# Embedding tower: low parts made in halves, transposes of gathered rows placed later, one block compared by tensor_scalar, and another last chunk

## The diff under test

The low part of a table is made in two instructions, one for each half of the blocks, each right before the one-hots of that half, and TensorE waits for each half by itself. A half is now four consecutive blocks, the last of which is ScalarE's. From the third table to the twelfth, one of VectorE's six blocks is compared by tensor_scalar, with the row number as a scalar in SBUF. The groups 1 to 3 of transposes come one half of a table later, the groups 7 and 8 two halves earlier, and group 9 ahead of the first fill; one group fewer stands between the third chunk's flips and rings. In the last chunk, the second layer's bias is put into its bank by a matmul with the identity, so VectorE adds none; the tiles are copied in three pieces, and the first layer's first output waits for each.

```diff
 ORDER = (
-    "wwgwwgwwgwwgwwwwgwwgwwgwwwwgwwowwoog"
-    "ffffpvvgrffffpTgvv1rgvv2Tffffp1gggr2gTffffp1r2T12"
+    "wwgwwwgwwgwwgwwwgwwgwwgwwgwwwwogwwoog"
+    "ffffpvvgrffffpTgvv1rgvv2Tffffp1ggr2gTffffp1r2T12"
 )
...
-    HALVES = [list(range(h * DVE_BLOCKS // 2, (h + 1) * DVE_BLOCKS // 2)) + [DVE_BLOCKS + h] for h in range(2)]
+    HALVES = [list(range(h * BLOCKS // 2, (h + 1) * BLOCKS // 2)) for h in range(2)]
...
         def mlp_bank(c, i):
-            return turned_ps[i] if c == CHUNKS - 1 else mlp_ps[i]
+            return turned_ps[1 - i] if c == CHUNKS - 1 else mlp_ps[i]
...
-            return mlp_bank(c, 0)[:, HALF:2 * HALF, :].rearrange("p a b -> p (a b)")
+            return mlp_ps[c == CHUNKS - 1][:, HALF:2 * HALF, :].rearrange("p a b -> p (a b)")
...
+                    if part is table_hi:
+                        pe.wait_ge(hi_made, source(k) + 1)
+                    else:
+                        pe.wait_ge(lo_made, 2 * source(k) + h + 1)
...
-                    wait_turns(pe, len(turns) - 1)
+                    wait_turn(pe, len(turns) - 2)
+                    nc.tensor.matmul(h2_ps(c), ident[:], b2_sb[:], start=True, stop=False)
                 pe.wait_ge(tiles_copied, c + 1)
                 for t in range(T1):
                     for k in range(KT):
+                        if c == CHUNKS - 1 and t == 0 and k > 0:
+                            pe.wait_ge(tiles_copied, c + 1 + k)
...
-                nc.vector.tensor_tensor(z_sb[:], h2_ps(c), b2_sb[:], ALU.add).then_inc(biased, 1)
-                dve.wait_ge(biased, c + 1)
-                nc.vector.scalar_tensor_tensor(z_sb[:], z_sb[:], 0.0, w3_sb[:], ALU.max, ALU.mult,
+                z = h2_ps(c)
+                if c < CHUNKS - 1:
+                    nc.vector.tensor_tensor(z_sb[:], z, b2_sb[:], ALU.add).then_inc(biased, 1)
+                    dve.wait_ge(biased, c + 1)
+                    z = z_sb[:]
+                nc.vector.scalar_tensor_tensor(z_sb[:], z, 0.0, w3_sb[:], ALU.max, ALU.mult,
...
-            def rest(k):
+            def rest(k, h):
...
+                of = slice(HALVES[h][0] * P, (HALVES[h][-1] + 1) * P)
+                nc.vector.tensor_tensor(table_lo[:, k % PARTBUFS, of], table_sb[:, k % TABLEBUFS, of],
+                                        table_hi[:, k % PARTBUFS, of].bitcast(F32), ALU.subtract).then_inc(lo_made, 1)
...
+                if h == 1 and k < WHOLE:
+
+                    b = blocks.pop()
+                    shape[1] -= 1
+                    nc.vector.tensor_scalar(onehot[:, k % PARTBUFS, b, 0:high - low], ids_wide[:, source(k) % TABLEBUFS, low:high],
+                                            row_no[:, b:b + 1], None, ALU.is_equal)
...
-                    if h == 0:
-                        rest(k)
+                    rest(k, h)
                     onehots(k, h)
...
+                for k in range(KT):
+                    nc.scalar.copy(packed_t[0:PAIRS, k, c * P:(c + 1) * P], ps[0:PAIRS, k, :]).then_inc(tiles_copied, 1)
```

More of the change, by code:

```diff
@@ L104, in dlrm_tower_kernel @@
     ACT_BLOCKS = 2
-    DVE_BLOCKS = BLOCKS - ACT_BLOCKS
-    HALVES = [list(range(h * DVE_BLOCKS // 2, (h + 1) * DVE_BLOCKS // 2)) + [DVE_BLOCKS + h] for h in range(2)]
-    assert ACT_BLOCKS == 2 and DVE_BLOCKS % 2 == 0
+    HALVES = [list(range(h * BLOCKS // 2, (h + 1) * BLOCKS // 2)) for h in range(2)]
+    assert ACT_BLOCKS == 2 and BLOCKS % 2 == 0
     plan = []
@@ L136, in dlrm_tower_kernel @@
     bank_at = [n % (WIDE_BANKS if n <= LAST_WHOLE else 2) for n in range(len(turns))]
+    assert turns[-1][0] == "tiles" and bank_at[-2:] == [1, 0]
     with ExitStack() as ctx:
@@ L201, in h2_ps @@
         def h2_ps(c):
-            return mlp_bank(c, 0)[:, HALF:2 * HALF, :].rearrange("p a b -> p (a b)")
-        y_ps = mlp_ps[1][0:CHUNKS, 2, :]
+            return mlp_ps[c == CHUNKS - 1][:, HALF:2 * HALF, :].rearrange("p a b -> p (a b)")
+        y_ps = mlp_ps[1][0:CHUNKS, 0, :]
         id_banks = [mlp_ps[1]] + turn_banks[WIDE_BANKS - 2 * FIRST + 1:]
@@ L295, in _ @@
                 if k >= TABLEBUFS:
-                    sp.wait_ge(lo_made, k - TABLEBUFS + 1)
+                    sp.wait_ge(lo_made, 2 * (k - TABLEBUFS + 1))
                     sp.wait_ge(dve_onehot, 2 * (k - TABLEBUFS + 1))
@@ L352, in whole @@
                 ps = turn_bank(turn_at["whole", k])
-                for part, made in ((table_hi, hi_made), (table_lo, lo_made)):
-                    pe.wait_ge(made, source(k) + 1)
+                for part in (table_hi, table_lo):
+                    if part is table_hi:
+                        pe.wait_ge(hi_made, source(k) + 1)
+                    else:
+                        pe.wait_ge(lo_made, 2 * source(k) + h + 1)
                     for b in HALVES[h]:
                         if part is table_hi:
-                            if b < DVE_BLOCKS:
+                            if b != HALVES[h][-1]:
                                 pe.wait_ge(dve_onehot, 2 * k + h + 1)
@@ L428, in layer2_ @@
                         pe.wait_ge(act_h1, HALF * c + t - HALF + 1)
-                    last = nc.tensor.matmul(h2_ps(c), h1_sb[:, t, :], w2_sb[:, t, :], start=(t == 0), stop=(t == T1 - 1))
+                    last = nc.tensor.matmul(h2_ps(c), h1_sb[:, t, :], w2_sb[:, t, :], start=(t == 0 and c < CHUNKS - 1), stop=(t == T1 - 1))
                 last.then_inc(layer2, 1)
@@ L515, in rest @@
                 wait(dve, product_done, 2 * (k - PARTBUFS + 1))
-                nc.vector.tensor_tensor(table_lo[:, k % PARTBUFS, :], table_sb[:, k % TABLEBUFS, :],
-                                        table_hi[:, k % PARTBUFS, :].bitcast(F32), ALU.subtract).then_inc(lo_made, 1)
+                of = slice(HALVES[h][0] * P, (HALVES[h][-1] + 1) * P)
+                nc.vector.tensor_tensor(table_lo[:, k % PARTBUFS, of], table_sb[:, k % TABLEBUFS, of],
+                                        table_hi[:, k % PARTBUFS, of].bitcast(F32), ALU.subtract).then_inc(lo_made, 1)
             def onehots(k, h):
@@ L553, in _ @@
                 onehots(k, 1)
-                rest(k)
+                rest(k, 0)
+                rest(k, 1)
             steps = {"whole": whole, "late": late, "group": group, "flips": flips, "ring": rings,
@@ L604, in distances @@
                 for i in range(ACT_BLOCKS):
-                    b = DVE_BLOCKS + i
+                    b = HALVES[i][-1]
                     of = first_ids(k, 1) if k < FIRST else ids_wide[:, source(k) % TABLEBUFS, low:high]
@@ L613, in onehots @@
                 low, high = columns(k)
-                nc.scalar.activation(onehot[:, k % PARTBUFS, DVE_BLOCKS:BLOCKS, 0:high - low], distance[:, :, 0:high - low],
+                nc.scalar.activation(onehot[:, k % PARTBUFS, :, 0:high - low].rearrange("p (h b) n -> p h b n", h=ACT_BLOCKS)[:, :, BLOCKS // 2 - 1, :], distance[:, :, 0:high - low],
                                      ACT.Relu, bias=1.0, scale=-1.0).then_inc(act_onehot, 1)
@@ L633, in tiles @@
             def tiles(c):
+                ps = turn_banks[bank_at[turn_at["tiles", c]]]
+                if c < CHUNKS - 1:
+                    act.wait_ge(tiled, c + 1)
+                    nc.scalar.copy(packed_t[0:PAIRS, :, c * P:(c + 1) * P], ps[0:PAIRS, 0:KT, :]).then_inc(tiles_copied, 1)
+                    return
                 act.wait_ge(tiled, c + 1)
-                nc.scalar.copy(packed_t[0:PAIRS, :, c * P:(c + 1) * P],
-                               turn_banks[bank_at[turn_at["tiles", c]]][0:PAIRS, 0:KT, :]).then_inc(tiles_copied, 1)
+                for k in range(KT):
+                    nc.scalar.copy(packed_t[0:PAIRS, k, c * P:(c + 1) * P], ps[0:PAIRS, k, :]).then_inc(tiles_copied, 1)
             def layer1_(c):
```

## The program it belongs to

```python
e = stack([tbl_f[ids[:, f]] for f in range(27)], axis=1)      # 512 x 27 x 128, float32
dot = einsum('bnd,bmd->bnm', e, e)
z = the 351 pairs of different features of dot                # 512 x 351
h = concatenate([z, dense_ctx], axis=1)                       # 512 x 367
h = maximum(h @ W_top1 + b_top1, 0)                           # 512 x 512
h = maximum(h @ W_top2 + b_top2, 0)                           # 512 x 256
y = h @ W_top3                                                # 512 x 1
```

## The kernel as it stood

| | |
|---|---|
| time, median of 3 runs | 113.24 us (113.08 to 113.58) |
| the profiled execution's own time | 112.64 us |
| its span in the trace | 110.7 us |
| PE busy | 97.9 us (88%) |
| DVE busy | 78.2 us (71%) |
| ACT busy | 68.1 us (61%) |
| POOL busy | 64.3 us (58%) |

### One profiled run, no edit

How to read it: one execution, slowest core, us unless ns; L and a number is a source line. 1 busy time by engine, 2 the same in 40 slices (tenths; PEclk the granted TensorE clock), 3 DMA queues, 4 the chain that set the end, 5 groups by cost and what they waited for, 6 DMA issues and landing times.

```text
span 110.7 us, 2391 instructions
## 1 busy us (share of the span) xinstructions
PE 97.9 (88%) x973; PEld 84.3 (76%) x973; DVE 78.2 (71%) x86; ACT 68.1 (61%) x111; POOL 64.3 (58%) x67
## 2 busy tenths in 40 slices
PE   4999996979799999049999999999999989988880
PEld 4596884847688887047899999999999977986860
DVE  4399999999999999916479979366132943197312
ACT  7299999979799999228397937231910195007120
POOL 2768777777786877777776777777774000000000
PEclk9999999999999999985999999999999999999999
DMA  1899968948868779996112121211122000000000
GB/s 17 328 271 393 332 176 295 244 148 281 196 218 280 134 264 161 375 349 167 49 47 56 47 65 44 67 49 53 47 64 59 1 0 0 6 0 0 6 0 1
DMA packets 6647, 14.65 MB, mean 132 GB/s; under 512 B 1686, under 2 KB 2458, under 8 KB 6636
## 3 DMA queue, kind: packets, MB, share of 16 engines
q1 hardware_dynamic: 4716, 10.56, 31.1%
q0 software_dynamic: 1920, 3.94, 12.8%
HBM read 14.49 MB, written 0.00 MB: 131 GB/s over the span
## 4 chain that ended last, share of the span: by engine, by line
PE 46%; POOL 27%; issue 9%; DMA 9%; DVE 3%; ACT 3%; SPq 0%; DVEq 0%; ACTq 0%
POOL rows L334 27%; PE prod_ps L392 14%; PE turned_ps L362 9%; DMA rows<-in_tbl,ids_sb 7%; PE prod_ps L362 6%; PE mlp_ps_dve L429 3%; PE turned_ps L417 3%; PE mlp_ps_dve L417 3%; PE mlp_ps_act L417 2%; DVE table_sb L471 2%; PE turned_ps L404 2%; PE turned_ps L375 2%; DMA ids_sb<-in_ids 2%; PE turned_ps L429 2%; ACT packed L453 1%
## 5 line engine op out<-in xcount | busy, mean ns | idle before, releaser
L334 POOL DMA_INDIRECT rows<-in_tbl,ids_sb x60 | 63.5, 1058 | 19.6 <-issue 17.7
L532 DVE TENSOR_TENSOR onehot<-ids_wide,mlp_ps_dve 128x1536 fp32r<-128x1536 int32 (+1 forms) x26 | 34.5, 1379 | 0.0
L516 DVE TENSOR_TENSOR table_lo<-table_sb,table_hi 128x1024 fp32r<-128x1024 f32 x12 | 14.6, 1220 | 5.5 <-ACT table_hi L593 5.5
L362 PE MATMUL prod_ps<-onehot,table_hi 128*128 128x512 f32 (+1 forms) x56 | 15.5, 400 | 0.0
L392 PE MATMUL prod_ps<-rows_t 128*59 128x54 f32 x512 | 15.3, 220 | 0.0
L392 PEld LDWEIGHTS prod_ps<-rows_t 128*59 128x59 f32 x512 | 14.8, 135 | 0.7 <-ACT rows_t L578 0.3
L471 DVE STREAM_TRANSPOSE table_sb<-prod_ps 128x864 f32<-128x864 f32 x8 | 8.2, 1062 | 9.8 <-PE prod_ps L392 9.1
L362 PE MATMUL prod_ps<-onehot,table_lo 128*128 128x512 f32 (+1 forms) x56 | 15.0, 392 | 0.0
L607 ACT ACTIVATE distance<-ids_wide,minus_row_no 128x512 f32<-128x512 int32 (+1 forms) x26 | 14.8, 621 | 0.1
L362 PE MATMUL turned_ps<-onehot,table_hi 128*128 128x256 f32 (+1 forms) x64 | 14.7, 355 | 0.1
L362 PE MATMUL turned_ps<-onehot,table_lo 128*128 128x256 f32 (+1 forms) x64 | 13.9, 341 | 0.0
(11 more groups left out here) (54 smaller groups left out, 107.3 us busy)
## 6 DMA issues: line engine op xcount, KB each, us to landing
table_sb<-in_tbl SPq DMA_DIRECT2D x12, 512.0 KB, 5.4
ids_wide<-in_ids_whole SPq DMA_DIRECT2D x10, 256.0 KB, 4.4
rows<-in_tbl,ids_sb POOLq DMA_INDIRECT x60, 3.9
w_sb<-in_w SPq DMA_DIRECT2D x1, 768.0 KB
w_sb<-in_w SPq DMA_DIRECT2D x1, 512.0 KB
w_sb<-in_w SPq DMA_DIRECT2D x1, 128.0 KB
b_sb<-in_b SPq DMA_DIRECT2D x1, 128.0 KB
packed_t<-in_dense SPq DMA_DIRECT2D x2, 10.0 KB
```

What stands on the lines that cost most here:

```text
L334: nc.gpsimd.indirect_dma_start(out=rows[:, c % ROWBUFS, slot - WHOLE, :], out_offset=None, in_=tables[slot][:, :], in_offset=bass.Indirect ...
L362: last = nc.tensor.matmul(ps[:].rearrange("d a b -> d (a b)")[:, 0:high - low], part[:, k % PARTBUFS, b * P:(b + 1) * P], onehot[:, k % PA ...
L516: nc.vector.tensor_tensor(table_lo[:, k % PARTBUFS, :], table_sb[:, k % TABLEBUFS, :], table_hi[:, k % PARTBUFS, :].bitcast(F32), ALU.subt ...
L532: nc.vector.tensor_tensor(onehot[:, k % PARTBUFS, blocks[0]:blocks[-1] + 1, 0:high - low], ids_wide[:, source(k) % TABLEBUFS, low:high].un ...
```

## Measured

New time over old: 0.956, so faster.

The changed kernel takes 108.09 us (107.98 to 108.16) where the kernel before took 113.16 us beside it (112.33 to 113.58): ratio 0.956, 95% interval 0.9504 to 0.9615. The profiled execution took 108.02 us with a span of 106.2 us, so 4.5 us of span are gone. Ratios compare fast runs alone, and of the seven runs of the kernel before beside the first four experiments (110.37 to 113.61 us, median 112.99) only two count as fast, so those four ratios lie above the quotients of the medians and their intervals are wide.

What follows compares the result with a forecast made beforehand. From about 44 us to the end TensorE was taken to set the time. The hole, third chunk and end gave 113.24 - 0.4 - 0.5 - 0.46 = 111.9 us, range 110.4 to 113.2.

Steps and rivals of the forecast that it cites:

- the hole in TensorE's work at 44.5 us: TensorE waits until 48.55 for GpSimd's 27th gather; an earlier gather, by up to 0.8 us, was counted as 0.4 us.
- the third chunk: Before the third tile stage ScalarE is last; one group copy leaves the stretch ahead of its two rings, counted 0.5 us.
- the end: In the last chunk the bias addition leaves the path, from 107.63 to the next operation at 108.09: 0.46 us.
- VectorE's period: VectorE's time per table was to fall from 4.46 to about 4.35 us, bringing the gather up to 0.8 us forward.
- The rival in which the tensor_scalar holds GpSimd out: On VectorE: no faster streaming, period 0.25 us longer, gather 2 us later, about 114.2 us; chance of slower 0.12.
- the new places of the early groups: In TensorE's order: the awaited group stays behind the same sixteen halves, so moving early groups buys little; no separate size.
- The tile copy in three pieces: At the end, splitting the 0.49 us copy gives nothing: three take longer together and the first output needs all.

Runs made afterwards that it cites:

- the first four experiments: Kernel before with new order alone, ratio 1.0123; changed kernel with old order, 0.9615; kernel before with weights loaded later, 0.9884; changed kernel without tensor_scalar, 0.972.

## Looking back

### Why the prediction was wrong

It said 111.9 us, 110.4 to 113.2; measured were 108.09 (113.16 before). It took 0.4 us off for the hole in TensorE's work at 44.5 us, 0.5 for the third chunk and 0.46 for the end. The direction was right and the first of these terms far too small.

- **The main cause of the gain** is that VectorE's low parts, made in two instructions of 0.68 us instead of one of 1.22, keep GpSimd's gathers waiting less, so that the 27th gather, the last of the seventh group of transposes, goes out ahead of a burst of loads instead of into it. With the low parts halved and nothing else of the change, the time was 107.59 us (113.3 beside it); with everything else of the change and the low part whole, 111.35 us. Before, that gather began at 40.54, 0.24 us behind the start of the last table's and the weights' loads, and took 7.87 us to land, while TensorE stood 4.03 us; with the halves alone it began at 37.04, and TensorE found the group ready at 42.94.
- **The step that failed:** the prediction took the landing as the start plus a fixed time, so that a gather 0.8 us earlier ends the hole 0.8 us earlier, and counted 0.4 us for it. But the loads begin at 40.1 to 40.3 us in both kernels, and the group that falls to them is complete at 48.4 us before (the seventh) and at 49.0 in the change (the eighth). The gather came 1.92 us earlier, and that moved the hole from the seventh group to the eighth, past one more full-width table; the first fill came 3.03 us earlier. That something delayed the gather was in the trace, as a landing of 7.87 us where the profile's median is 3.9; it was read as given. With the weights held back in the kernel before, the landing took 5.6 us and the hole shrank from 4.03 to 1.97 us at the same start of the gather; what held it for the rest is not shown.
- **GpSimd's stalls were reckoned by VectorE's period**, the time from one table's low part to the next. The period came out as 4.39 us, where 4.35 was said, and the tensor_scalar as 0.47 us, where 0.4 was said. But the gather's gain does not follow the period: in the changed kernel without the tensor_scalar the period is 4.53 and the gather began at 38.21, before the 38.62 of the change. It follows the sum of the stalls of the first 26 issues, 4.8 us before, 2.8 after, 2.4 without the tensor_scalar and 1.4 with the halves alone (what each issue took above 0.95).
- **The rival in which the tensor_scalar holds GpSimd out**, so that the gather lands 2 us later and the kernel takes 114.2 us, was half right: it does hold GpSimd out, by 0.16 us for each table, but it also runs fast, so it costs little. The change without it took 107.79 us.
- **That the new places of the early groups buy little** was right: with the new order alone the kernel took 112.45 us beside 112.99, no difference that the runs resolve; TensorE reached the seventh group 1.8 us earlier and stood there 1.3 us longer. The new place of the eighth group, two halves earlier, was not weighed at all; in the change it is where TensorE now stands 2.48 us, and in the changed kernel with the old order there was no such hole (107.28 us). So the parts do not add up: the halves alone gained 5.7 us and all the rest without them 1.95, but the whole change 5.1. With the halves alone the first fill came at 56.05, in the change, which asks for the eighth group earlier, at 57.94.
- **The third chunk's stretch** was right and slightly small: 0.79 us instead of 0.5, one group copy and its hand-over ahead of ScalarE's rings.
- **The end** was 0.71 us instead of 0.46. The bias addition left the path as said. The tile copy in three pieces, for which nothing was counted, did take longer as said (0.60 us instead of 0.48), yet the time from the start of the last tile transposes to the first layer's first matmul fell from 1.22 us to 0.91, although the first output needs all three pieces: TensorE starts behind the first piece. No run has this part alone.

### What to carry to other kernels

When an engine stands waiting for a DMA that took twice the usual time, look at what the queues began just before it: here a start 1.92 us earlier brought the landing 6.9 us forward, and holding back loads that nobody needs yet brought it 2.3 us forward. A lead of about a tenth of a microsecond over the loads was not enough for a gather, one of 1.4 us was. Where GpSimd issues gathers, count how long each instruction of VectorE with two inputs in SBUF shuts it out, and cut such instructions into short ones with other work between them. After such a change look again at the order: the places that were tuned to a late gather may now put the wait at the next one.

### What the runs showed of the hardware that was not expected

- A tensor_tensor of VectorE with both inputs in SBUF held an indirect DMA's issue on GpSimd until it ended: an issue that began 0.38 us after a 1.22 us low part took 1.66 us instead of 0.95. The Trainium skill, "SBUF — State Buffer", section "Who interferes with whom", says that a VectorE instruction with two SBUF inputs contends with a GpSimd instruction that reads SBUF, and that the port pair they share is an exclusive lock; the trace agrees, for an issue that takes its row numbers from SBUF. The same section infers that a tensor_tensor leaves descriptor generation alone; these issues show otherwise. Compares with one input in PSUM (1.74 us) stretched no issue.
- The same section says that a tensor_scalar can take both ports, and then contends with GpSimd too. The trace agrees here as well: in the change, an issue that met a tensor_scalar ended 0.89 us after it, 0.16 us late. This instruction took 0.47 us for 512 columns of int32, where the tensor_tensor needs 1.21 for 1024.
- Halving an instruction cost VectorE little (two of 0.68 for one of 1.22) and took more than half of the shut-out time from GpSimd: between 25 and 43 us, with the halves alone, an issue of 1.3 us stands between six of 0.94 to 0.95, where before every third took 1.66.
- The hole has a tail: behind it four matmuls of 512 columns took 1.89 us instead of 1.07, at a granted clock of 0.93 of full speed on average over 44 to 50 us and 0.84 over 50 to 58, that is, at the lower of its two levels for part of the time. From 48.93 to 53.35 three sets of four took 4.42 us, where a set took 0.92 ahead of the hole, so the tail cost about 1.7 us more (an estimate from these rows). In seven runs of the kernel before, the time went with the mean granted clock: 110.37 us at 0.997, 111.79 and 112.28 at 0.984 and 0.985, 112.99 to 113.61 at 0.969. With the halves alone TensorE never stood longer than 0.28 us between 38 and 56 us, and the granted clock stayed at 1.00 in both stretches.
